# Longer runs of zero products on TensorE between the small products of a conditioning chain, and in front of a stream of expert products

**Profiler page.** How to read it: one execution, slowest core, us unless ns; L and a number is a source line. 1 busy time by engine, 2 the same in 40 slices (tenths; PEclk the granted TensorE clock), 3 DMA queues, 4 the chain that set the end, 5 groups by cost and what they waited for, 6 DMA issues and landing times.

```text
span 110.6 us, 1562 instructions
## 1 busy us (share of the span) xinstructions
PE 103.0 (93%) x449; PEld 81.2 (73%) x449; DVE 78.2 (71%) x173; ACT 81.8 (74%) x147; POOL 66.6 (60%) x102
## 2 busy tenths in 40 slices
PE   5897899957999999999999999999999999999990
PEld 2361687837888888888888888888888888888860
DVE  0599906999698669797777776868683799595730
ACT  3246449991999997979797979797979997978440
POOL 4759889999006709998799994213133889440400
PEclk9995589999999999999999999999999999999999
DMA  3997994000000089994000000000000000000005
GB/s 88 330 350 211 425 412 193 0 3 6 0 0 3 27 279 253 405 414 162 0 0 0 0 0 0 3 0 0 6 0 0 0 0 0 0 0 3 0 0 190
DMA packets 3880, 10.40 MB, mean 94 GB/s; under 512 B 544, under 2 KB 1056, under 8 KB 3872
## 3 DMA queue, kind: packets, MB, share of 16 engines
q1 hardware_dynamic: 3680, 10.25, 25.4%
q0 software_dynamic: 64, 0.00, 0.7%
q10 hardware_dynamic: 128, 0.05, 0.2%
HBM read 9.75 MB, written 0.56 MB: 93 GB/s over the span
## 4 chain that ended last, share of the span: by engine, by line
PE 78%; DVE 6%; ACT 5%; DMA 5%; issue 2%; SPq 1%; DVEq 0%
PE z_ps L828 40%; PE o_all L828 38%; DMA w_raw<-exp_w_dram 5%; DVE hid_lo L769 2%; ACT z_ps L545 2%; ACT hid_hi L543 1%; DVE h_all L688 1%; SPq L261 1%; DVE t_stats L628 1%; ACT w_hi L494 1%; ACT h_hi L489 1%; DVE t_s L664 1%; DVE t_s L653 0%; SPq L267 0%; ACT out_sb L576 0%
## 5 line engine op out<-in xcount | busy, mean ns | idle before, releaser
L769 DVE TENSOR_TENSOR hid_lo<-z_ps,hid_hi 128x512 fp32r<-128x512 f32 x64 | 43.9, 689 | 21.8 <-ACT z_ps L545 20.9
L543 ACT ACTIVATE hid_hi<-z_ps,packed 128x512 fp32r<-128x512 f32 x53 | 36.7, 692 | 14.8 <-PE z_ps L828 11.4
L545 ACT ACTIVATE z_ps<-z_ps,packed 128x512 f32<-128x512 f32 x64 | 42.1, 659 | 1.2
L407 POOL TENSOR_TENSOR y_sum<-y_sum,weighted 128x512 f32<-128x512 f32 x15 | 19.3, 1295 | 22.9 <-DVE weighted L782 22.6
L828 PE MATMUL z_ps<-h_hi,w_hi 128*128 128x512 f32 x64 | 26.2, 410 | 1.2 <-ACT h_hi L489 1.2
L828 PE MATMUL z_ps<-h_hi,w_lo 128*128 128x512 f32 x64 | 25.7, 401 | 0.0
L828 PE MATMUL o_all<-hid_hi,w_hi 128*128 128x512 f32 x64 | 25.2, 394 | 0.0
L828 PE MATMUL o_all<-hid_lo,w_hi 128*128 128x512 f32 x64 | 25.0, 391 | 0.0
L828 PE MATMUL o_all<-hid_hi,w_lo 128*128 128x512 f32 x64 | 24.9, 389 | 0.0
L828 PE MATMUL z_ps<-h_lo,w_hi 128*128 128x512 f32 x64 | 24.4, 390 | 0.0
L343 POOL TENSOR_TENSOR w_lo<-w_raw,w_hi 128x512 fp32r<-128x512 f32 x16 | 20.9, 1308 | 1.2
(11 more groups left out here) (135 smaller groups left out, 67.3 us busy)
## 6 DMA issues: line engine op xcount, KB each, us to landing
w_raw<-exp_w_dram SPq DMA_DIRECT2D x8, 512.0 KB, 10.4
combine_all<-combine_dram SPq DMA_DIRECT2D x6, 512.0 KB, 8.4
combine_all<-combine_dram SPq DMA_DIRECT2D x4, 256.0 KB, 4.1
x_tok<-x_tokens_dram SPq DMA_DIRECT2D x2, 256.0 KB, 3.1
y_sum<-x_features_dram SPq DMA_DIRECT2D x1, 512.0 KB, 9.5
out_dram<-out_sb SPq DMA_DIRECT2D x1, 256.0 KB, 2.1
out_dram<-out_sb SPq DMA_DIRECT2D x2, 128.0 KB, 2.1
packed<-params_dram SPq DMA_DIRECT2D x1, 251.5 KB, 3.1
```

The source lines that it names most:

```text
L407: nc.gpsimd.tensor_tensor(y_sum[:, b, :], y_sum[:, b, :], weighted[g % NT][:, :], ALU.add)\
L543: nc.scalar.activation(hid_hi[u % NH][:, :], z_ps[u % NZ][:, :], ACT.Relu, bias=bias)\
L545: nc.scalar.activation(z_ps[u % NZ][:, :], z_ps[u % NZ][:, :], ACT.Relu, bias=bias)\
L769: nc.vector.tensor_tensor(hid_lo[u % NH][:, :], hid, hid_hi[u % NH][:, :].bitcast(F32), ALU.subtract).then_inc(lo_ready, 1)
```

**Old kernel.**

| | before |
|---|---|
| median of 3 runs | 116.8 us (116.42 to 117.09) |
| the profiled execution's own time | 112.37 us |
| its span | 110.6 us |
| TensorE products busy | 103.0 us, 93% of the span |
| ScalarE / VectorE / GpSimd busy | 81.8 / 78.2 / 66.6 us |
| mean granted TensorE clock | 0.967 |
| share of the chain that ended last | PE 78%, DVE 6%, ACT 5%, DMA 5% |

**Computes.**

```python
B, N, D, E, FF, SE, SH = 2, 512, 128, 8, 512, 64, 128
h = layernorm(x) * ln_g + ln_b                       # over the 128 features of a token
h_norm = (h - h.mean(1)) * rsqrt(h.var(1) + 1e-8)    # over the 512 tokens
se = subj_emb[subject_ids]                           # (2, 64): the embedding chain
hyp = relu(se @ hyp_w1 + hyp_b1) @ hyp_w2 + hyp_b2
sty = relu(hyp @ sty_w1 + sty_b1) @ sty_w2 + sty_b2
gamma, beta = split(sty)
h = h_norm * (softplus(gamma) + 1e-8) + beta
gates = top-2 of softmax(h @ router_w), normalised
y = sum over 8 experts: gate * (relu(h @ w1 + b1) @ w2 + b2)
out = rotate(x + y)                                  # fixed 2x2 rotations by theta and phi
```

**Modification.** Between the small products the zero products become 512 columns wide in place of 256, one more of 512 columns and one of 256 are added, and eight in place of four stand in front of the stream.

```diff
             m.then_inc(subject_mm, 1)
-            keep_warm(1, HALF)
+            keep_warm(1, T)
             pe.wait_ge(subject_act, 1)
             mm(small_ps[:, 2:2 + B], param("hyp_w1"), emb_t[:, :]).then_inc(subject_mm, 1)
-            keep_warm(2, HALF)
+            keep_warm(2, T)
             pe.wait_ge(params2_loaded, 16)
             pe.wait_ge(subject_act, 2)
             mm(small_ps[:, 4:4 + B], param("hyp_w2"), hyp_1[:, :]).then_inc(subject_mm, 1)
+            keep_warm(1, T)
             pe.wait_ge(consts_ready, 3)
             transpose_tokens(0, range(2))
             pe.wait_ge(subject_act, 3)
             mm(small_ps[0:SH // 2, 6:6 + B], param("sty_w1"), hyp_2[:, :]).then_inc(subject_mm, 1)
             transpose_tokens(0, range(2, TT))
+            keep_warm(1, HALF)
             pe.wait_ge(subject_act, 4)
             mm(small_ps[:, 8:8 + B], param("sty_w2")[:, 0:P], sty_1[:, :]).then_inc(subject_mm, 1)
             mm(beta_ps[:, 0:B], param("sty_w2")[:, P:2 * P], sty_1[:, :]).then_inc(subject_mm, 1)
-            keep_warm(4, T)
+            keep_warm(8, T)
```

**Outcome.**

| | before | changed |
|---|---|---|
| median | 116.91 us | 114.99 us |
| range | 116.42 to 117.09 (4 runs) | 114.95 to 116.54 (4 runs) |
| the profiled execution's own time | 112.37 us | 114.95 us |
| its span | 110.6 us | 113.1 us |
| mean granted clock | 0.967 | 0.970 |

A forecast was written before the change was run, and what follows sets the result against it. The prediction took TensorE at half clock to bound the kernel where the change acts. Its terms, 1.4 - 0.3 - 0.1 = 1.0 us gained, gave 115.8 us, between 115.1 and 116.9.

The forecast's parts named there:

- The first step: TensorE's clock halves at 7 to 8 us until 14 to 15 us; nine products take 3.79 us, 1.7 us over full clock.
- The step that added zero products would keep the clock up, or bring it back for the stream: Clock either does not fall at 7.9 us or is back when the stream starts at 11.44 us.
- where the forecast had 1.4: At the stream's first products, some 1.4 of 1.7 us remain, since the low product waits for h_lo, ready at 13.67 us.
- A further 0.3 us: Loss at batch 1's transposes, which wait for GpSimd's tokens, complete at 17.90 us.
- The step that put the cost of the added zero products at 0.1 us: Zero products between the small ones, and the last of the eight, delay gamma and beta or the stream about 0.1 us.
- The step "behind it TensorE runs nearly without gaps and the gain should reach the end": After the stream's first products and the transposes, no gaps absorb the 1.0 us gain before the kernel's end.
- The strongest way named for a slower kernel: Clock stays low, eight zero products end at 12.2 us, stream starts 0.6 us or more later: 117.4 us; slower, 0.11.

The follow-up runs named there:

- the two later comparisons: Changed kernel, unedited, rerun beside the kernel before on two chips: means 115.34 against 114.72 us, and 115.40 against 114.36 us.

**Why the prediction was wrong.**

The prediction was 115.8 us, 1.0 us less than before. The first comparison gave 114.99 us, just below the range of 115.1 to 116.9 us, against 116.91 us. That the first comparison showed a gain at all looks like luck of the draw: its four executions of the kernel before took 116.4 to 117.1 us, and only six of 49 later ones took as long. Further executions gave no dependable difference: 16 of the changed kernel have the median 114.96 and the mean 115.37 us, 53 of the kernel before 115.31 and 114.98 us. The main cause is that TensorE's clock stood at half speed in different places from execution to execution of one and the same kernel, at a cost of 1 to 3 us each. The change gains about 1.1 us where the clock is up at the first small product, and nearly nothing where it is not, which was so in eight of eleven traces, and by their times and recorded clocks in 31 of 49 executions of the kernel before. And it goes with a fall of the clock further on, in front of the ninth unit, that by the same signs all 16 of its executions had and 27 of 49 of the kernel before.

The first step said that the clock falls at 7.9 us, in the middle of the small products, and is back at 14 to 15 us. That is what the one profiled execution did, and this is the step that failed first. In eight of the eleven traces taken (of all versions) it was not up at all there: the seven zero products at the very start and all small products ran at half clock, and it rose only at 12.9 to 16.5 us. The step took one execution for all. The profile had a warning in it: the profiled execution took 112.37 us beside a median of 116.8.

The step that added zero products would keep the clock up, or bring it back for the stream, held in part. In the changed kernel's profiled execution the clock never fell there, and the time from the first small product to the first product of the second layer was 10.71 us in place of 11.92, a gain of 1.2 us. Once the stream had begun, full clock saved 1.1 us up to the second layer (4.00 in place of 5.12 us), where the forecast had 1.4. A further 0.3 us that it took off, because the transposes of batch 1 would wait for GpSimd's tokens, did not come: the tokens were complete at 18.26 us and the transposes started at 18.39 us, right behind the product in front of them. With the clock low at the start and eight zero products in front, it was back at 13.2 and 13.8 us where the narrow ones stood between, and at 12.9 to 15.5 us where the wide ones did; with four it stayed low through all eight high products, to about 16 us. The Trainium skill, "TensorE: Matmul & The Clock Gate", section "What's actually happening", says that the hardware's watching isn't tied to the start of the kernel and that one kernel shows a different number of slow products from run to run; the traces agree, with the clock up at the first small product (4.6 to 5.2 us) in three of them and rising between 12.9 and 16.5 us in eight; of the three traces of the changed kernel as it stands, one is of the first kind and two of the second.

The step that put the cost of the added zero products at 0.1 us is the one that failed in the kernel itself. It holds where the clock is up: 6.71 us to the stream in place of 6.58 and 6.80. Where it is low, which was the more frequent case, the wide products between the small ones stand in TensorE's program order ahead of the chain's next product, and a 512-wide one takes 0.43 us. That makes the chain 0.7 us longer (8.37 in place of 7.65 us with four in front), and the eight in front, behind which the stream starts 0.4 to 0.5 us after h_hi in place of 0.15 us, add up to 0.4 us more: 8.6 to 8.75 us in place of 7.65, some 1.1 us in all. Nearly all that the change saves in the stream's first products is lost here. So from the first small product to the second layer the whole change took 12.3 to 13.5 us in four traces, 13.0 us on average, where the kernel before took 13.07 in the one trace that began so. With eight in front and the narrow ones kept it took 11.96 and 11.99 us. In two of the four the clock also rose later, at about 15.5 us; whether the wide ones have a part in that was not settled.

The step "behind it TensorE runs nearly without gaps and the gain should reach the end" missed the wait of 1.8 us in front of logits(1), the product in front of the ninth unit, which stands in the kernel before as in the changed one. The 1.2 us that the profiled execution of the changed kernel had gained did reach logits(1): it starts 19.6 us behind the first small product in place of 20.8. Behind it they were lost. In four of the six traces in which nothing filled the wait, the clock fell behind it, for about 3.4 us in three and 6.8 us in one, nearly half of which is lost. With seven zero products in the wait none of five traces showed the fall. From the start of logits(1) to the end the traces take 85.1 us at full clock (85.7 in two that also waited 0.4 us for h_lo), 86.7 us with the short fall and 88.2 us with the long one. This moves the time by more than the change does. It stood in all three traces of the changed kernel, and in one of three of the others. The timed executions say the same with larger numbers, through their times and mean clocks: 22 of 49 of the kernel before look like its traces without the fall, 112.0 to 115.0 us, and none of 16 of the changed one, on the same two chips 19 of 36 against none of 12. So the change most likely makes the fall more frequent; how it does that, nothing here shows. An estimate from these counts: a fall that costs 1.6 to 3.1 us, in all executions in place of 55%, adds 0.7 to 1.4 us to the mean. A gain of 1.1 us in the 18 of 49 executions that have the clock up at the start takes 0.4 us off. The difference, 0.3 to 1.0 us longer, is near the 0.6 and 1.0 us that the two later comparisons measured.

The strongest way named for a slower kernel, a clock that stays low and zero products that end behind h_hi, came half true, in the executions that begin at half clock. The stream started 0.4 us late behind the zero products where 0.6 was forecast. The clock came back early, at 12.9 and 13.9 us, in two of the four traces, and only at 15.3 to 15.5 us in the other two. These took 13.33 and 13.51 us to the second layer in place of 13.07.

What stays open: the 1.9 us between the first medians. The clocks of the four executions of the kernel before in that comparison are not on record, and the difference did not come back in two others, so the explanation by the clocks that those eight executions drew is argued and not shown. Nor is it settled what sets the clock at the start, which differs between executions of the same instructions, or why the changed kernel with the wait filled took 112.97 us on one chip and 115.50 us on another.

The best version kept the narrow zero products between and had eight in front of the stream and seven in the wait: 112.59 us (12 executions, 111.61 to 113.65) beside 114.72 us (19) of the kernel before. That is the filling and the eight together. The eight alone gave 114.15 us (10) beside 115.58 (13), and the filling alone 113.89 us (4) beside the same 115.58 and 113.62 us (12) beside 114.36 (17).

**What to carry to other kernels.**

Zero products that hold TensorE's clock belong where it waits anyway, not ahead of a product on a chain of dependent ones. Seven in a wait of 1.8 us delayed nothing; between the small products a 512-wide one takes 0.43 us at half clock in place of 0.23, and that is the case in which they are meant to help. Before sizing a gain at one place from one trace, set the profiled execution's own time beside the median; if they lie some per cent apart, take several profiles and count how often each stretch of half clock comes. The mean granted clock of each timed execution, beside its time, then sorts the executions that have no trace. A change whose worth is the size of those stretches needs many executions of both kernels on one chip: here four of each said 1.9 us shorter, and six beside 19 and six beside 17 said 0.6 and 1.0 us longer.

**What the runs showed of the hardware.**

The recorded clock was 1.00 where TensorE was at 1.2 GHz. In each trace the seven zero products at the start take 3.17 us, 0.45 us each, with 1.00 beside them, and in eight of the eleven traces this went on to 12.9 us and later. The four in front of the stream of the kernel before took 0.47 us each at a recorded 0.50. The Trainium skill, "TensorE: Matmul & The Clock Gate", section "Seeing it yourself", says that these records have been observed to be unreliable; the traces agree, and the spacing of equal products (0.43 or 0.23 us at 512 columns) told the clock each time.

A wait of 1.8 us in a stream that was otherwise without gaps was followed by half clock for 3.4 or 6.8 us in four of six traces, and not in the other two, of nearly the same instructions.

The first small product, which waits for its parameters, started 4.4 to 5.2 us after the start. The version of the kernel does not set this: three traces of the changed kernel alone have 4.5, 5.1 and 5.2 us.
